# A 40-tap filter per channel on TensorE: 32x32 array tiles from compact weights in place of block-diagonal 128x128 weights

## The diff under test

`T`, its builds and its zeroing go, and with them `ends`, `late` and `tail`. The filter's matmuls read the 32x32 pieces where they lie in `runs`: each multiplies 32 rows (one quadrant) of one slot by a 32x32 weight, moving 128 columns, and writes 32 partitions of one PSUM bank. A third lag block takes the place of `late`. The 64 slots go in 4 sets of 16; a set is 4 slots x 3 lags x 4 row quadrants x 4 column quadrants = 192 matmuls, and takes four PSUM banks, one for each row quadrant, which ScalarE evicts with four copies. The program is unrolled there. The pads ahead of each batch hold the negated bias. The constant per channel is multiplied by W2 on TensorE into one bias row for each batch, which GpSimd adds to `x`, now chunk by chunk between its low parts. W2's rows are laid out on the host in the new order of channels. The first half of the channels has four pairs of buffers for high and low parts, and the output four pairs of PSUM banks.

```diff
-    LAGS = 2
-    LATE = TAPS - 1 - L
+    LAGS = 3
     LEAD = LAGS - 1
     G = KH * L
-    GS = 4
-    DVE_Q = 3
+    C = 4
     SLOTS = 4
-    USES = G // GS // SLOTS
+    SETS = G // C // SLOTS
+    PAIRS = 4
     RUN = LAGS * L
     WROW = RUN + L
-    assert 0 <= LATE < L
-    C_TAPS, C_TAIL, C_SUM, C_MW0, C_B1, C_ALL = 0, TAPS, 2 * TAPS, 2 * TAPS + 1, 2 * TAPS + 2, 2 * TAPS + 3
+    assert TAPS - 1 + L - 1 < LAGS * L
+    C_SUM, C_MW0, C_B1, C_Y = 0, 1, 2, 3
...
+        yhi = [[hi[j][0] for j in range(2)] + [sb(f"yhi{j}", [P, N], f32r) for j in range(2)], [hi[j][1] for j in range(2)]]
+        ylo = [[lo[j][0] for j in range(2)] + [sb(f"ylo{j}", [P, N], f32r) for j in range(2)], [lo[j][1] for j in range(2)]]
...
-        last_ps = y_ps[0][:, 0:D]
+        sets_ps = [xT_ps + y_ps, pT_ps + o_ps]
+        out_ps = [xT_ps, y_ps, pT_ps, o_ps]
+        last_ps = xT_ps[0][:, 0:D]
...
-        def build_T(copy, s, q, use):
-
...
 
...
-            nc.gpsimd.memset(p[:, :, :, 0:LEAD], 0.0).then_inc(zeroed, 1)
-            for s in range(SLOTS):
...
+            pool.wait_ge(W1h_done, 1)
+            nc.gpsimd.tensor_tensor(W1l[:, :, :], W1[:, :, :], W1h[:, :, :].bitcast(f32),
+                                    ALU.subtract).then_inc(W1l_done, 1)
...
             def add_biases(k):
 
-                at = x[:, ds(k * 2, 2), :]
-                nc.gpsimd.tensor_tensor(at, at, biasrow[:, :].unsqueeze(1).to_broadcast([P, 2, D]),
-                                        ALU.add).then_inc(biases_added, 1)
-
-            pool.wait_ge(biasrow_done, 1)
-            with pool.Fori(0, CHUNKS - 1) as k:
+                for u in range(2):
+                    at = x[:, chunk_tiles(k, 2 * u, 2), :]
+                    nc.gpsimd.tensor_tensor(at, at, biasrows[:, k // CPB, :].unsqueeze(1).to_broadcast([P, 2, D]),
+                                            ALU.add).then_inc(biases_added, 1)
+            def y_low(k):
+                pool.wait_ge(yhi_done[0], k + 1)
+                if k >= PAIRS:
+                    pool.wait_ge(first_half_used, k - PAIRS + 1)
+                nc.gpsimd.tensor_tensor(ylo[0][k % PAIRS][:, :], yT[0][:, k * N:(k + 1) * N],
+                                        yhi[0][k % PAIRS][:, :].bitcast(f32), ALU.subtract).then_inc(ylo_done[0], 1)
+            with pool.Fori(0, CHUNKS) as k:
                 add_ffn(k)
-            with pool.Fori(0, 2 * (CHUNKS - 1)) as k:
-                pool.wait_ge(ffn_added[1], CHUNKS - 1)
-                add_biases(k)
-
-            add_ffn(CHUNKS - 1)
             for u in range(2):
                 pool.wait_ge(ffn_added[u], CHUNKS)
-                add_biases(2 * (CHUNKS - 1) + u)
-
...
+            pool.wait_ge(biasrows_done, 1)
+            for k in range(CHUNKS):
+                add_biases(k)
+                y_low(k)
...
+            act.wait_ge(b1rep_loaded, 16)
+            nc.scalar.activation(p[:, :, :, 0:LEAD], b1rep[:, :].unsqueeze(2).unsqueeze(3).to_broadcast([P, G, B, LEAD]),
+                                 ACT.Copy, scale=-1.0).then_inc(pads_done, 1)
...
-            def take_y(i, s):
-
...
+            def take_y(S):
+                act.wait_ge(y_mm, S + 1)
+                for q in range(Q):
+                    nc.scalar.activation(y[:, :, :].rearrange("p (s q) n -> p s q n", q=Q)[:, S * SLOTS:(S + 1) * SLOTS, q, :],
+                                         sets_ps[S % 2][q][:, :].rearrange("p (s n) -> p s n", s=SLOTS),
+                                         ACT.Copy).then_inc(y_done[q], 1)
+            def y_high_first(k):
+                act.wait_ge(turned[0], k + 1)
+                if k >= PAIRS:
+                    act.wait_ge(first_half_used, k - PAIRS + 1)
+                nc.scalar.activation(yhi[0][k % PAIRS][:, :], yT[0][:, k * N:(k + 1) * N], ACT.Copy).then_inc(yhi_done[0], 1)
+            def y_high_second(k):
+                act.wait_ge(turned[1], k + 1)
+                if k >= 2:
+                    act.wait_ge(o_mm[1], CHUNKS + k - 1)
+                nc.scalar.activation(yhi[1][k % 2][:, :], yT[1][:, k * N:(k + 1) * N], ACT.Copy).then_inc(yhi_done[1], 1)
+            take_y(0)
             take_ffn(CHUNKS - 1)
-            for s in range(SLOTS):
-                if s in (1, 2):
...
+            take_y(1)
+            take_y(2)
+            y_high_first(0)
+            y_high_first(1)
+            take_y(3)
+            y_high_first(2)
+            y_high_first(3)
+            for k in range(CHUNKS):
+                y_high_second(k)
+                if k + PAIRS < CHUNKS:
+                    y_high_first(k + PAIRS)
...
-            def add_late_tap(h, m):
-
...
+            dve.wait_ge(const_done, KH)
+            for h in range(KH):
+                for b in range(B):
+                    last = V.tensor_scalar(constrep[:, h, b, :], ones[:, :], const[:, h, b:b + 1], None, ALU.mult)
+            last.then_inc(constrep_done, 1)
...
+            dve.wait_ge(constrow_mm, 1)
+            dve.wait_ge(biasrow_done, 1)
+            V.tensor_tensor(biasrows[:, :, :], pT_ps[1][:, :].rearrange("p (b c) -> p b c", b=B),
+                            biasrow[:, :].unsqueeze(1).to_broadcast([P, B, D]), ALU.add).then_inc(biasrows_done, 1)
+            def from_filter_layout(h, k):
+                src = y[:, h * L:(h + 1) * L, k * (N // L):(k + 1) * (N // L)].rearrange("p r n -> p n r")
+                V.transpose(yT[h][:, k * N:(k + 1) * N].rearrange("p (n i) -> p n i", i=L), src).then_inc(turned[h], 1)
+            def y_low(k):
 
                 dve.wait_ge(yhi_done[1], k + 1)
-                V.scalar_tensor_tensor(lo[j][1][:, :], yT[1][:, ds(k * N, N)], const[:, 1, k // CPB:k // CPB + 1],
-                                       hi[j][1][:, :].bitcast(f32), ALU.add, ALU.subtract).then_inc(ylo_done[1], 1)
+                V.tensor_tensor(ylo[1][k % 2][:, :], yT[1][:, k * N:(k + 1) * N], yhi[1][k % 2][:, :].bitcast(f32),
+                                ALU.subtract).then_inc(ylo_done[1], 1)
...
-            def filter_slot(i, s):
-
-                pe.wait_ge(T_built[s], Q * (i + 1))
-                pe.wait_ge(y_done[s % 2], i * (SLOTS // 2) + s // 2)
-                for g in range(GS):
+            def filter_set(S):
+                for s in range(SLOTS):
                     for lag in range(LAGS):
-                        moving = p[:, ds(i * (SLOTS * GS) + s * GS + g, 1), :, LEAD - lag:LEAD - lag + NB]
-                        last = mm(y_ps[s % 2][:, g * B * NB:(g + 1) * B * NB], T[s][:, g, lag, :, :].rearrange("p q j -> p (q j)"),
-                                  moving.rearrange("p g b n -> p (g b) n"), start=(lag == 0), stop=(lag == LAGS - 1))
-                last.then_inc(y_mm[s % 2], 1)
-
-            pe.wait_ge(taps_done, 1)
+                        for q in range(Q):
+                            rows = slice(q * L, (q + 1) * L)
+                            for c in range(C):
+                                g = (S * SLOTS + s) * C + c
+                                last = mm(sets_ps[S % 2][q][c * L:(c + 1) * L, s * B * NB:(s + 1) * B * NB],
+                                          runs[rows, g, lag * L:(lag + 1) * L], p[rows, g, :, LEAD - lag:LEAD - lag + NB],
+                                          start=(lag == 0), stop=(lag == LAGS - 1))
+                last.then_inc(y_mm, 1)
+            pe.wait_ge(pads_done, 1)
+            pe.wait_ge(runs_loaded, 16 * Q)
             pe.wait_ge(p_done[0], CHUNKS)
-            pe.wait_ge(zeroed, 4 + SLOTS)
-            filter_slot(0, 0)
-
             pe.wait_ge(xsum_done, 1)
             for h in range(KH):
                 for d in range(KH):
-                    last = mm(xT_ps[0][:, B * h:B * h + B], W1[:, d, h * P:(h + 1) * P], xsum[:, d, :],
+                    last = mm(pT_ps[0][:, B * h:B * h + B], W1[:, d, h * P:(h + 1) * P], xsum[:, d, :],
                               start=(d == 0), stop=(d == KH - 1))
             last.then_inc(total_mm, 1)
-            for s in range(1, SLOTS):
-                filter_slot(0, s)
+            filter_set(0)
             pe.wait_ge(p_done[1], CHUNKS)
-            with pe.Fori(1, USES - 1) as i:
-                for s in range(SLOTS):
-                    filter_slot(i, s)
             feed_forward(CHUNKS - 1, 1)
-            for s in range(SLOTS):
-                filter_slot(USES - 1, s)
+            pe.wait_ge(constrep_done, 1)
+            pe.wait_ge(W2n_loaded, 16)
+            for b in range(B):
+                for h in range(KH):
+                    last = mm(pT_ps[1][:, b * D:(b + 1) * D], constrep[:, h, b, :], W2n[:, h, :],
+                              start=(h == 0), stop=(h == KH - 1))
+            last.then_inc(constrow_mm, 1)
+            pe.wait_ge(biasrows_done, 1)
+            for u in range(2):
+                pe.wait_ge(o_taken[u], CHUNKS)
+            filter_set(1)
+            for S in range(2, SETS):
+                for q in range(Q):
+                    pe.wait_ge(y_done[q], S - 1)
```

(188 more changed lines are left out.)

107 lines of the change are left out of this document (17 added, 90 removed).

## The computation

```python
def _layernorm(x, axis=-1, eps=1e-05):
    m = jnp.mean(x, axis=axis, keepdims=True)
    v = jnp.var(x, axis=axis, keepdims=True)
    return (x - m) / jnp.sqrt(v + eps)

def _fsmn_memory(p, memory_weights):        # M = 40 taps, per channel
    M = memory_weights.shape[0] - 1
    b, t, d = p.shape
    rhs = memory_weights[1:][::-1].T[:, None, :]
    lhs = jnp.pad(p.transpose(0, 2, 1), ((0, 0), (0, 0), (M - 1, 0)))
    band = jax.lax.conv_general_dilated(lhs, rhs, window_strides=(1,), padding='VALID', feature_group_count=d, ...).transpose(0, 2, 1)
    cs = jnp.cumsum(p, axis=1)
    band_sum = cs - jnp.pad(cs, ((0, 0), (M, 0), (0, 0)))[:, :t]
    total = cs[:, -1:]
    return band + memory_weights[0] * (total - band_sum)

def _L0_attn_ref(input_data, W1, bias1, W2, bias2, memory_weights):
    p = jnp.matmul(input_data, W1) + bias1
    p = _fsmn_memory(p, memory_weights)
    return jnp.matmul(p, W2) + bias2

def _L0_ffn_ref(input, weight, alpha, bias):
    w_eff = ternary_quantize(weight) * alpha     # delta = 0.7 * mean(abs(weight))
    return jnp.einsum('bsd,od->bso', input, w_eff) + bias

# L0_attn_input_data: (2, 2048, 256) fp32; W1, W2, weight: (256, 256); memory_weights: (41, 256)
xn = _layernorm(x)
out = x + _L0_attn_ref(xn, ...) + _L0_ffn_ref(xn, ...)
```

## Where the time went without the edit

| | before |
|---|---|
| median of 3 runs | 142.17 us |
| lowest to highest | 142.09 to 145.48 us |
| span of the profiled execution | 143.3 us |
| VectorE (DVE) busy | 128.7 us (90%) |
| TensorE (PE) busy | 118.8 us (83%) |
| ScalarE (ACT) busy | 73.8 us (52%) |
| GpSimd (POOL) busy | 67.2 us (47%) |
| VectorE's share of the chain that ended last | 71% |

### One profiled run, no edit

How to read it: one execution, slowest core, us unless ns; L and a number is a source line. 1 busy time by engine, 2 the same in 40 slices (tenths; PEclk the granted TensorE clock), 3 DMA queues, 4 the chain that set the end, 5 groups by cost and what they waited for, 6 DMA issues and landing times.

```text
span 143.3 us, 2589 instructions
## 1 busy us (share of the span) xinstructions
PE 118.8 (83%) x786; PEld 105.5 (74%) x786; DVE 128.7 (90%) x276; ACT 73.8 (52%) x163; POOL 67.2 (47%) x64
## 2 busy tenths in 40 slices
PE   7949979999999999969900958899754998989992
PEld 7938758887769687769800858789654987979991
DVE  0679498999999999999999999999999989999992
ACT  4165246797888979545420025435661137585700
POOL 8164900715427063749999910000793003467720
PEclk9995699999999999999995599999997799999999
DMA  4984049999900000000000000000000000446477
GB/s 144 269 271 155 0 110 335 275 187 190 174 10 0 0 0 5 0 0 0 0 2 0 0 5 0 0 0 0 0 0 5 0 0 0 146 161 205 153 253 259
DMA packets 18685, 11.87 MB, mean 83 GB/s; under 512 B 9290, under 2 KB 18676, under 8 KB 18676
## 3 DMA queue, kind: packets, MB, share of 16 engines
q1 hardware_dynamic: 18676, 11.76, 31.5%
HBM read 7.46 MB, written 4.29 MB: 82 GB/s over the span
## 4 chain that ended last, share of the span: by engine, by line
DVE 71%; PE 18%; DMA 4%; issue 3%; ACT 1%; SPq 1%; DVEq 0%
DVE T L189 16%; DVE p L521 12%; DVE late L620 7%; DVE p L629 6%; DVE lo L515 6%; DVE stats L474 5%; PE y_ps L846 4%; DMA W<-in_L_attn_W_dram 4%; DVE newt L494 2%; PE o_ps L881 2%; DVE p L196 2%; DVE tail L656 2%; PE o_ps L886 2%; PE o_ps L883 2%; DVE x L705 2%
## 5 line engine op out<-in xcount | busy, mean ns | idle before, releaser
L846 PE MATMUL y_ps<-p,T 128*128 128x128 f32 (+1 forms) x256 | 34.8, 296 | 15.9 <-DVE T L189 14.8
L846 PEld LDWEIGHTS y_ps<-p,T 128*128 128x128 f32 x256 | 32.7, 208 | 17.9 <-issue 12.4
L278 POOL TENSOR_TENSOR x<-x,ffn 128x512 f32 (+1 forms) x16 | 20.5, 1304 | 46.2 <-ACT ffn L350 46.2
L189 DVE COPY T<-runs 32x256 f32<-32x256 f32 x50 | 25.0, 500 | 1.1
L423 ACT ACTIVATE y<-y_ps 128x512 f32 (+1 forms) x16 | 9.6, 598 | 31.6 <-PE y_ps L846 31.6
L284 POOL TENSOR_TENSOR x<-x,biasrow 128x512 f32 (+1 forms) x16 | 21.4, 1370 | 0.2 <-POOL x L278 0.2
L521 DVE STREAM_TRANSPOSE p<-pT_ps 128x512 f32<-128x512 f32 x16 | 17.1, 1135 | 2.1 <-PE pT_ps L765 2.1
L629 DVE STREAM_TRANSPOSE p<-y 128x512 f32<-128x512 f32 x16 | 17.0, 1081 | 0.6 <-issue 0.4
L776 PE MATMUL o_ps<-wT,hi 128*128 128x256 f32 x64 | 15.9, 289 | 0.2 <-ACT wT L391 0.2
L757 PE MATMUL pT_ps<-hi,W1h 128*128 128x512 f32 x32 | 14.6, 455 | 1.1 <-ACT hi L343 1.0
L322 ACT ACTIVATE xn<-x,shift,rstd 128x256 f32 (+1 forms) x26 | 13.7, 592 | 3.0 <-DVE shift L509 3.0
(11 more groups left out here) (89 smaller groups left out, 241.4 us busy)
## 6 DMA issues: line engine op xcount, KB each, us to landing
out_dram<-x SPq DMA_DIRECT2D x15, 256.0 KB, 2.2
x<-n_L_attn_input_data_dram SPq DMA_DIRECT2D x7, 512.0 KB, 6.1
runs<-padded_taps SPq DMA_DIRECT2D x4, 512.0 KB, 9.9
x<-n_L_attn_input_data_dram SPq DMA_DIRECT2D x2, 256.0 KB, 3.1
W<-in_L_attn_W_dram SPq DMA_DIRECT2D x2, 256.0 KB, 6.1
ffn<-in_L_ffn_weight_dram SPq DMA_DIRECT2D x1, 256.0 KB, 6.1
out_dram<-x SPq DMA_DIRECT2D x2, 128.0 KB, 2.1
biases<-in_L_attn_bias_dram SPq DMA_DIRECT2D x1, 128.0 KB, 5.0
```

The lines of the kernel that those rows point to most:

```text
L189: copy(T[s][rows_q, :, :, q, :], runs[rows_q, ds(use * (SLOTS * GS) + s * GS, GS), :].rearrange("p g (l j) -> p g l j", j=L)).then_inc(T_b ...
L278: nc.gpsimd.tensor_tensor(at, at, ffn[u][:, :].rearrange("p (t c) -> p t c", t=2), ALU.add).then_inc(ffn_added[u], 1)
L846: last = mm(y_ps[s % 2][:, g * B * NB:(g + 1) * B * NB], T[s][:, g, lag, :, :].rearrange("p q j -> p (q j)"), moving.rearrange("p g b n -> ...
```

## A guess before measuring

With VectorE's builds gone, the prediction took TensorE alone to bound the filter stage and GpSimd's work to set the output stage. Start 60.7 + filter 34 + interval 5 + output 32 = 132 us, range 117 to 160 us.

## Measured

The edit cost 4.3% of the run time.

| | before | after |
|---|---|---|
| median | 142.26 us | 148.53 us |
| lowest to highest | 142.09 to 145.48 us | 147.87 to 148.97 us |
| ratio, 95% interval | | 1.0426 [1.0371, 1.0482] |
| span of the profiled execution | 143.3 us | 146.6 us |
| VectorE busy | 128.7 us | 88.4 us |

The account below looks back on a forecast made before the run.

Parts of the forecast that it names:

- What bounds the stage: Filter stage: VectorE's builds of T (25.0 us) set the pace before; with them gone, TensorE alone would.
- The filter's term, 34 us at 22 ns a pair: Filter stage: 1536 load-and-matmul pairs in place of 256, at an estimated 22 ns each, take 34 us.
- The price of 30 ns for small loads one after another: Filter stage: a 32-column load costs a quarter of 119 ns if small loads follow one another, 46 us in all.
- The interval between the first and second set, 5 us: Between the first two filter sets: last feed-forward, the constant's products and their wait, 5 us by estimate.
- The output stage, 32 us: After the filter: GpSimd alternates 16 bias adds with 8 low parts, 33.8 us together, mostly after the third set; 32 us.
- The strongest way to the slower side, 185 us: Filter: an fp32 matmul's second instruction waits for its first, 119 ns a matmul, 91 us; slower by over 2%: 0.37.
- Start 61.6 us (forecast 60.7): Filter's start: moves little, to 60.7 us, without the early builds between the transposes that ended at 63.65 us.
- The likeliest case: Whole kernel: 132 us, the sum of the terms; faster by over 2% was given 0.55.

Follow-up runs that it names:

- the kernel with both edits: Changed kernel with each filter set looped over one slot (three quarters of the filtering left out) and all bias adds before the low parts; 127.38 us, ratio 0.8937.

## Afterwards

### Why the prediction was wrong

**The main cause.** The filter's 768 small matmuls are 1536 load-and-matmul pairs, 3072 instructions of straight code, and TensorE worked its code off faster than new code came. It stood still ten times, 11.5 us in all, mostly after 256 instructions, and where 128 pairs lay between two restarts, 3.45 to 3.81 us passed from one to the next, one 16 KB packet of code each time. With the same number of small matmuls run from loops, so that the code was short (that kernel computes a quarter of the channels four times over and leaves out the rest), it took 130.62 us instead of 148.53, 8.5% less than before the change; with those loops written out again it took 148.25 us. The Trainium skill, Advanced Engine Details and Errata, section ISA Cache, gives a cache line as "16KB → 256 instructions"; the trace agrees, with bursts of 128 loads and 128 matmuls between the stops.

**The half clock beside it.** The granted clock fell to 0.50 for most of the stage, but while the code set the pace this cost little. At full clock 128 pairs took 1.90 us and a stop of 1.84 us followed; at half clock they took 2.82 us and 0.91 us followed: 3.73 us both times. In the other two runs with straight code there is one such full-clock burst each, with a stop of 2.11 and of 1.81 us behind it, where the stops behind half-clock bursts were 0.6 to 1.3 us.

**What bounds the stage: right as to the engine.** The prediction said that VectorE's builds set the pace before and that TensorE alone would after. VectorE's busy time fell from 128.7 to 88.4 us, and it idled for 11.1 and 15.0 us before its transposes of the filter's output. But this bought little, as the stage then waited for TensorE's code: it went from 51.8 to 48.5 us.

**The filter's term, 34 us at 22 ns a pair: the step that failed.** It counted the load-and-matmul pairs as TensorE's work alone and put nothing for bringing in their code. The pairs' own price was set too high: at full clock one took 14.8 ns (128 pairs in 1.90 us), 23 us for 1536, and run from loops all four sets took 23.8 us. But with the straight code they took 41.4 us, at some 29 ns a pair between two restarts. Divided by the trace that is 23 us of pairs at full clock, 11.5 us of stops, and 6.8 us by which about 940 pairs were longer at half clock (22.0 ns); at full clock the stops would have been longer, so the 6.8 us are not what the clock cost. The price of 30 ns for small loads one after another did not come either: they overlap. The Trainium skill, TensorEngine Tiling (Array Packing), section Instruction Overhead, says of each matmul: "~60 cycle overhead"; at 2.4 GHz that is 25 ns, an estimate from that page. Taken as the least step between two matmuls, it is not what the trace shows for single instructions, of which one came every 14.8 ns; a matmul of the program, two of them, took 29.6 ns.

**The interval between the first and second set, 5 us: too low.** It took 7.1 us, from 71.5 to 78.6 us, as most of the feed-forward matmuls and of the constant's products in it ran at half clock (0.50 until 76.8 us); here the clock did cost time. With the looped code, at full clock, it took 4.7 us, from 67.2 to 71.9 us.

**The output stage, 32 us: too low, and its pace only in part what was forecast.** It took 36.5 us. The forecast had GpSimd set its pace, with bias adds and low parts in turn. GpSimd did work without a break from 112.8 to 135.0 us, having stood still for 20.2 us in the filter stage before its first low part and 3.9 us more before its third. But with all bias adds moved ahead of the low parts, into that time, the stage still took 34.0 us: VectorE and TensorE still went through its middle chunks in rounds of 4.07 us, where the kernel before needed 2.9 to 3.3 us, and that was in no term. The whole kernel took 144.44 us with that edit (ratio to before 1.0071), 3.5% of the kernel before less than the change; the profiles show 2.5 us of it in the output stage, and 1.4 us ahead of anything the edit touches. Running the filter from loops was worth 12.8%, 18 us.

**The strongest way to the slower side, 185 us: did not come.** The second instruction of an fp32 matmul did not hold up the rest for the length of a full pair; at full clock one of the 768 matmuls went through every 30 ns, not every 119. The time came out slower by another way.

**The sum.** Start 61.6 us (forecast 60.7), sets 41.4 (34), interval 7.1 (5), output 36.5 (32): 146.6 us in the profile, where the forecast was 132. The likeliest case missed by 16.5 us of the measured median, and on the wrong side of the kernel before; the stated range, 117 to 160 us, holds 148.53.

Against the kernel before, the account in the profiles is: start -1.2 us, filter stage -3.3 us, output stage +7.8 us, together +3.3 us. The medians lie 6.3 us apart; the profiled execution of the kernel before took some 3 us more than its median, and where these lie no run shows.

What is only argued, and not tried: why the clock fell. It fell to 0.50 at 66.6 us, after a stop from 64.6 to 66.5, and again at 87.1 us, after one from 84.4 to 86.2; in the filter stage of the looped kernel, with no such stop, it stayed at 1.00. In the kernel before it fell at 75.1 us, while TensorE waited 6.9 us for its filter weights. No run kept the stops and the clock apart. How the code is brought in is known only by its pace: each packet ended 1.2 to 1.6 us before TensorE went on, and what passes in between the trace does not show.

### What to carry to other kernels

When a change turns few large instructions into many small ones, count the instructions of the straight code as well as their work: here 256 instructions, 128 pairs of 15 to 22 ns, were worked off in 1.9 to 2.8 us, and TensorE could start on the next 256 only every 3.45 to 3.81 us. A loop whose body is short enough to stay (192 instructions here) takes those stops away; every turn used the same addresses here, and what addresses that move with the loop would cost was not tried. And where one engine has work that nothing waits for (the bias adds) in turn with work that waits for a late input, put the first ahead, or it stands idle early and is late at the end; but look too for what paces the stage once that engine is free, as it gave only 2.5 of the 7.8 us that the output stage had lost.

### What the runs showed of the hardware that was not expected

- Load-and-matmul pairs of 32x32 array tiles, 128 fp32 columns, went at 14.8 ns at full clock and 22.0 ns at half clock; twice the clock gave 1.49 times the pace.
- In straight code of such pairs TensorE stopped ten times, for 0.6 to 1.9 us, eight times with 128 pairs (256 instructions) since its last restart. In the changed kernel the restarts were 3.45 to 3.81 us apart then, at either clock, with one 16 KB packet of instructions for each, which started 1.0 to 1.2 us after a restart and ended 1.2 to 1.6 us before the next.
- A VectorE subtraction of 128x512 (fp32r out) took 0.68 us alone and 1.63 us where it began while GpSimd's of the same size was under way; in the kernel with both edits one that began at 92.1 us took 4.99 us, with GpSimd at work without a break until 98.3 us. In the kernel with the bias adds ahead this did not lengthen the output's rounds, which were 4.07 us with either.
